# A graph kernel: key stage with one stored copy and digits per fetch, count stage with 125-value comparisons and joins in twos

### What does this kernel compute?

```python
h = jnp.maximum(_layernorm(x, axis=-1), 0.0)
# layer 0
msg = h[src] + edge_attr_64
agg_sum = segment_sum(msg, dst, 3125)
deg = segment_sum(ones, dst, 3125)
h0 = (1.0 + eps[0]) * h + agg_sum / maximum(deg, 1.0)[:, None]
h0 = relu(_batchnorm(h0 @ W1 + b1, gamma1, beta1))
x = x + relu(_batchnorm(h0 @ W2 + b2, gamma2, beta2))
# layer 1, three of these in a row on relu(layernorm(x)), the last added to x with its residual
norm = -dinv[row] * dinv[col]
Tx1 = segment_sum(norm[:, None] * Tx0[col], row, 3125); out = Tx0 @ W[0] + Tx1 @ W[1]
for k in range(2, 6): Tx2 = 2 * segment_sum(norm[:, None] * Tx1[col], row, 3125) - Tx0; out += Tx2 @ W[k]; ...
```

### What was edited?

In the key stage the keys are stored once, as a flat list, and gathered at any element. The halo of each partition's keys is gone, and so are the eight overlapping copies. The row counts come from a coarse comparison (blocks of 625 nodes) and a fine one inside the block, joined by 32 matmuls; constants come from VectorE and not GpSimd; x is loaded behind the edges. Each gathered piece is split into digits, turned and copied by itself. The relu and the fp16 parts of h move into the count stage's first tiles. In the count stage the one-hot rows have 125 values instead of 128, the offsets of the edge features are made on ScalarE (four instructions for each tile), and the means of two tiles are joined together, in the odd tile.

```diff
-    full, rest, HALO = E // EPP, E % EPP, W - ROW
...
         def _(sp):
-            sp.dma_start(tiles3(b.xa[:, :], D), A.x.rearrange("(i p) c -> p i c", p=T)).then_inc(x_in, 16)
             sp.wait_ge(key_made, 1)
-            store_keys(sp, 0)
-            sp.wait_ge(h_made, G)
-            sp.dma_start(b.h_dram, b.xca[:, :]).then_inc(h_stored, 16)
-            for j in range(NB):
-                sp.wait_ge(gathered[j], 16)
+            sp.dma_start(b.key_dram.rearrange("(p c) -> p c", c=EPP), b.keyf[:, :]).then_inc(key_stored, 16)
...
-            wide_nw = NW + PADN
-            for r in range(RPP):
-                nc.vector.tensor_scalar(b.before[:, r * wide_nw:(r + 1) * wide_nw], b.windex[:, :],
-                                        b.rowend[:, r:r + 1], None, ALU.is_gt).then_inc(before_made, 1)
+            nc.vector.tensor_tensor(tiles3(b.heq[:, :], NB), wide(b.rhi[:, :], NB),
+                                    steps[:, 0:NB, 0].unsqueeze(1).broadcast_to([P, s.RPP, NB]), ALU.is_equal)
...
+            for rows in rows_of:
+                k0, kn = rows[0] // 2, len(rows) // 2
+                nc.vector.tensor_tensor(lower[:, k0:k0 + kn], steps[:, 0:T, :].unsqueeze(1).broadcast_to([P, kn, T, 2]),
+                                        tiles3(b.rlo[:, :], 2)[:, k0:k0 + kn, :].unsqueeze(2).broadcast_to([P, kn, T, 2]),
+                                        ALU.is_gt).then_inc(before_made, 1)
...
             for j in range(NB):
+                cols = slice(j * W, (j + 1) * W)
+                kw, md, lod, m16, l16 = (t[0:T, cols] for t in (b.kw, b.md, b.lod, b.m16, b.l16))
                 dve.wait_ge(gathered[j], 16)
...
+                link(nc.vector.tensor_scalar(kw, kw, b.wkey0[0:T, j:j + 1], float(-T), ALU.subtract, ALU.max))
+                link(nc.vector.tensor_scalar(md, kw, float(T * P), 1.0 / T, ALU.min, ALU.mult))
+                nc.vector.tensor_scalar(m16, md, MAGIC, MAGIC, ALU.add, ALU.subtract).then_inc(digits_made, 1)
...
+def relu_tiles(nc, s, b, act, hw, tiles):
+    act.wait_ge(hw.scales_made, 1)
+    for i in tiles:
+        cols = slice(i * s.D, (i + 1) * s.D)
+        nc.scalar.activation(b.xca[:, cols], b.xa[:, cols], ACT.Relu, bias=b.sta[:, i:i + 1],
+                             scale=b.sta[:, 3 * s.G + i:3 * s.G + i + 1]).then_inc(hw.h_made, 1)
...
         def compare(to, at, blocks):
-            nc_to = to[:, 0:blocks * 2 * P * 2].rearrange("p (w t r h) -> p w t r h", h=2, r=P, t=2)
+            nc_to = to[:, 0:blocks * 2 * T * 2].rearrange("p (w t r h) -> p w t r h", h=2, r=T, t=2)
...
-        def targets(i, odd, pair):
-            dve.wait_ge(dk_in[odd], 16 * NF * (pair + 1))
-            nc.vector.scalar_tensor_tensor(b.rel[:, :], dk[odd][:, :], b.tfirst[:, ds(i, 1)], b.goff[:, :],
-                                           ALU.subtract, ALU.subtract).then_inc(q.rel_made, 1)
...
-                if joins and g == 2:
-                    join_sums(nc, s, b, dve, i - 2, q)
+                if g == 0 and isinstance(i, int) and i == 1:
+                    lower_parts(nc, s, b, dve, hw)
+                if joined is not None and g == 2:
+                    pair_sums(joined, 2)
...
         with dve.Fori(1, (G - 1) // 2) as pair:
-            tile(2 * pair, 0, pair)
-            tile(2 * pair + 1, 1, pair)
+            tile(2 * pair, 0)
+            tile(2 * pair + 1, 1, pair - 1)
...
+        pe.wait_ge(hw.lower_made, 1)
         with pe.Fori(0, (G - 1) // 2) as pair:
             next_tile(2 * pair, 1, pair)
...
+        def targets(i, odd, pair):
+            act.wait_ge(dk_in[odd], 16 * NF * (pair + 1))
+            for j, n in enumerate(FC):
+                cols = slice(FAT[j], FAT[j] + n)
+                last = nc.scalar.activation(b.rel[:, cols], dk[odd][:, cols], ACT.Identity,
+                                            bias=b.nfirst[:, ds(i * NF + j, 1)])
+            last.then_inc(q.rel_made, 1)
...
+                if g == 3 and more:
+                    next_targets(j + 2, odd, pair + 1)
+            stage_sums(nc, s, b, act, j, odd, q, joined)
...
         start_counts(act, q)
+        targets(0, 0, 0)
         for g in range(NG):
             move_group(0, 0, g)
+            if g == 3:
+                next_targets(1, 1, 0)
+            relu_tiles(nc, s, b, act, hw, chunks_at(g, G))
+        upper_parts(nc, s, b, act, hw)
```

More of the change, by code:

```diff
@@ L145, in place @@
     W = WROWS * ROW
[L146 to L150, removed]
+    fx0_at = c_at - 2 * FN * D * 4
+    run(digits, c_at, [
+        ("dsti", P, s.EPP, I32), ("srci", P, s.EPP, I32), ("keyf", P, s.EPP, F32),
+        ("lolt", P, s.RPP * T, F16), ("onest", P, T, F16), ("heq", P, s.RPP * s.NB, F16), ("hlt", P, s.RPP * s.NB, F16),
+        ("hsum", P, s.NB, F16), ("rhi", P, s.RPP, F16), ("rlo", P, s.RPP, F16), ("rowmax", P, s.RPP, F32),
+        ("rowend", P, s.RPP, F32)])
+    run(c_at, top, [
+        ("lanes", P, 1, F32), ("rowidx", P, s.NB, I32), ("row0", P, s.NB, F32), ("wkey0", P, s.NB, F32),
         ("kw", P, s.NB * W, F32), ("md", P, s.NB * W, F32), ("lod", P, s.NB * W, F32),
@@ L245, in keys_phase, with load_edges, copy_digits @@
     var_a, std_a = sem("var_a"), sem("std_a")
-    dve_own, pool_own = sem("dve_own_a"), sem("pool_own_a")
+    dve_own = sem("dve_own_a")
     ps = b.ps
[L249 to L259, removed]
-        for j in range(NB):
[L261 to L265, removed]
+    PIECES = 4
+    rows_of = [range(c * s.RPP // PIECES, (c + 1) * s.RPP // PIECES) for c in range(PIECES)]
+    lower = b.lolt[:, :].rearrange("p (r t h) -> p r t h", t=T, h=2)
+    def load_edges(engine, edge, tile, landed):
+        rows = edge[0:full * EPP].rearrange("(p c) -> p c", c=EPP)
+        engine.dma_start(tile[0:LATE, :], rows[0:LATE, :]).then_inc(landed, 16)
+        engine.dma_start(tile[LATE:full, :], rows[LATE:, :]).then_inc(landed, 16)
+        tail = edge[full * EPP:E].rearrange("(p c) -> p c", p=1)
+        engine.dma_start(tile[full:full + 1, 0:rest], tail).then_inc(landed, 16)
+    def copy_digits(engine, j):
+        for t in range(2):
+            view = b.digits[:, :].rearrange("p (i w t h) -> p i w t h", h=HALF, w=WT, t=2)
+            to = view[:, j * s.TB:(j + 1) * s.TB, :, t, :]
+            at = (2 + j) * BANK + t * HALF * P
+            digit = ps[:, at:at + HALF * P].rearrange("p (h c) -> p h c", h=HALF)[:, :, 0:T]
+            engine.activation(to, digit.rearrange("p h (i w) -> p i w h", w=WT), ACT.Copy).then_inc(ms_copied, 1)
     with nc.Block() as block:
@@ L269, in _ @@
         def _(sp):
-            sp.dma_start(tiles3(b.xa[:, :], D), A.x.rearrange("(i p) c -> p i c", p=T)).then_inc(x_in, 16)
             sp.wait_ge(key_made, 1)
-            store_keys(sp, 0)
-            sp.wait_ge(h_made, G)
-            sp.dma_start(b.h_dram, b.xca[:, :]).then_inc(h_stored, 16)
-            for j in range(NB):
-                sp.wait_ge(gathered[j], 16)
+            sp.dma_start(b.key_dram.rearrange("(p c) -> p c", c=EPP), b.keyf[:, :]).then_inc(key_stored, 16)
             sp.wait_ge(row0_summed, 1)
+            sp.wait_ge(key_stored, 16)
@@ L297, in _ @@
[L297 to L312, removed]
+            nc.gpsimd.iota(b.lanes[:, :], [[0, 1]], base=0, channel_multiplier=1,
+                           allow_small_or_imprecise_dtypes=True).then_inc(lanes_made, 1)
@@ L321, in _ @@
                 load_targets(pool, s, b, A, i, i, q)
-            for j in range(NB):
-                pool.wait_ge(gathered[j], 16)
         @block.tensor
         def _(pe):
-            pe.wait_ge(ones_made, 2)
-            for r in range(RPP):
[L330 to L339, removed]
+            pe.wait_ge(consts_made, 1)
+            for c, rows in enumerate(rows_of):
+                pe.wait_ge(before_made, c + 1)
+                for r in rows:
+                    nc.tensor.matmul(ps[0:T, 0:NB], lower[:, r // 2, :, r % 2], b.heq[:, r * NB:(r + 1) * NB],
+                                     start=(r == 0), stop=False)
+            nc.tensor.matmul(ps[0:T, 0:NB], b.onest[:, :], b.hsum[:, :], start=False, stop=True).then_inc(row0_summed, 1)
+            pe.wait_ge(ident_made, 2)
             pe.wait_ge(rows_made, 2)
@@ L349, in _ @@
             last.then_inc(firsts_made, 1)
[L350 to L356, removed]
+            for j in range(NB):
+                for t, digit in enumerate((b.m16, b.l16)):
+                    pe.wait_ge(digits_made, 2 * j + t + 1)
+                    for h in range(HALF):
+                        at = (2 + j) * BANK + (t * HALF + h) * P
+                        q0 = (j * HALF + h) * P
+                        last = nc.tensor.matmul(ps[:, at:at + T], digit[0:T, q0:q0 + P], b.ident16[0:T, 0:T],
+                                                start=True, stop=True)
                 last.then_inc(turned, 1)
-            pe.wait_ge(counted, 1)
-            nc.tensor.matmul(ps[0:1, 0:2], b.onec[:, :], b.cnt[:, :], start=True,
+            pe.wait_ge(counted, 2)
```

(189 more changed lines are left out.)

201 lines of the change are left out of this document (93 added, 108 removed).

### What does the profiler show before the change?

The page is one execution under the profiler, slowest core; times in us unless marked ns, Lnnn a source line. Parts: engine busy times, 40 slices in busy tenths (PEclk is TensorE's granted clock), DMA queues, the critical chain, the costliest instruction groups (busy, mean ns, idle before and its releaser), DMA issues.

```text
span 953.2 us, 24578 instructions
## 1 busy us (share of the span) xinstructions
PE 850.4 (89%) x8964; PEld 534.7 (56%) x8964; DVE 687.3 (72%) x1593; ACT 300.4 (32%) x699; POOL 81.6 (9%) x162
## 2 busy tenths in 40 slices
PE   2258888888888889999999999999999999999997
PEld 1247777777777456455455554554555545555554
DVE  4889999999995366666666766666667666676664
ACT  0446776767676532211111121111111221111111
POOL 3511222222110200000000000000000000000000
PEclk9999999999999566999999999999999999999999
DMA  6254544545451300000000000000000000000001
GB/s 220 80 177 149 157 150 141 166 137 170 126 174 46 64 2 2 1 1 1 1 1 1 1 1 1 1 1 2 1 1 1 1 1 1 1 1 1 1 6 29
DMA packets 34145, 48.11 MB, mean 50 GB/s; under 512 B 15991, under 2 KB 20443, under 8 KB 34082
## 3 DMA queue, kind: packets, MB, share of 16 engines
q1 hardware_dynamic: 27298, 42.25, 13.8%
q0 software_dynamic: 4224, 1.90, 1.7%
q10 hardware_dynamic: 2560, 3.10, 1.0%
HBM read 41.44 MB, written 5.79 MB: 50 GB/s over the span
## 4 chain that ended last, share of the span: by engine, by line
PE 59%; DVE 1%; ACT 1%; issue 1%
PE ps L1293 51%; PE ps L1276 4%; PE ps L1311 3%; PE ps L979 1%; DVE sum L1489 1%; ACT other L1412 0%; ACT hN L1399 0%; ACT bB L1399 0%; DVE ua L1549 0%; DVE ua L1527 0%; DVE hc L1552 0%; ACT hTp L1387 0%
## 5 line engine op out<-in xcount | busy, mean ns | idle before, releaser
L1293 PE MATMUL ps<-C,vs 125*128 125x500 f16 (+1 forms) x2625 | 516.5, 352 | 0.0
L1293 PEld LDWEIGHTS ps<-C,vs 125*128 125x128 f16 x2625 | 240.3, 98 | 239.3 <-issue 2.2
L1412 ACT ACTIVATE other<-ps 64x250 f32<-64x250 f32 (+1 forms) x195 | 71.4, 366 | 428.5 <-PE ps L1293 427.4
L658 DVE TENSOR_TENSOR hot<-digits,iotas 128x2560 f16<-128x2560 f16 x125 | 185.0, 1482 | 11.1 <-PE ps L725 8.5
L1489 DVE TENSOR_TENSOR sum<-ps,other 64x250 f32<-64x250 f32 (+1 forms) x195 | 79.0, 405 | 124.7 <-ACT other L1412 122.5
L725 PE MATMUL ps<-hot 128*128 128x125 f16 x1250 | 95.7, 222 | 29.3 <-DVE hot L658 28.3
L773 ACT ACTIVATE C<-ps 125x625 f32 (+1 forms) x125 | 90.0, 721 | 65.5 <-PE ps L725 64.0
L725 PEld LDWEIGHTS ps<-hot 128*128 128x128 f16 x1250 | 76.6, 99 | 41.3 <-ACT C L773 23.5
L512 ACT ACTIVATE C<-ps 125x500 f32 (+3 forms) x175 | 88.5, 540 | 16.8 <-PE ps L492 16.8
L486 PE MATMUL ps<-hs,C 125*128 125x129 f16 x625 | 70.4, 222 | 15.9 <-ACT stageh L519 15.5
L598 POOL DMA_DIRECT2D dk<-in_dst_dram x100 | 54.5, 545 | 172.1 <-issue 172.1
(11 more groups left out here) (177 smaller groups left out, 632.3 us busy)
## 6 DMA issues: line engine op xcount, KB each, us to landing
fx<-in_edge_attr_dram SPq DMA_DIRECT2D x50, 352.0 KB, 3.5
fx<-in_edge_attr_dram SPq DMA_DIRECT2D x25, 384.0 KB, 3.8
fx<-in_edge_attr_dram SPq DMA_DIRECT2D x25, 320.0 KB, 3.6
key_dram<-keyf SPq DMA_DIRECT2D x4, 512.0 KB, 9.0
key_dram<-keyf ACTq DMA_DIRECT2D x4, 512.0 KB, 7.9
dk<-in_dst_dram POOLq DMA_DIRECT2D x50, 5.5 KB, 3.2
xa<-in_x_dram SPq DMA_DIRECT2D x1, 781.2 KB
h_dram<-xca SPq DMA_DIRECT2D x1, 781.2 KB
```

Of the source, the lines that this page charges most:

```text
L658: return nc.vector.tensor_tensor(nc_to, digit.unsqueeze(3).broadcast_to([P, blocks, 2, P, HALF]), both_iotas.unsqueeze(1).broadcast_to([P, ...
L1293: last = nc.tensor.matmul(ps[:, at:at + kn * T], source[:, k * 2 * D:(k + 1) * 2 * D], b.C[:, k * s.NP + k0 * T:k * s.NP + (k0 + kn) * T], ...
L1412: last = nc.scalar.activation(other[n % 2][to_row:to_row + D, 0:w], ps[row:row + D, at + k * T:at + k * T + w], ACT.Copy)
```

### What were the times without the change?

| what | before |
| --- | --- |
| time, median of 3 runs (lowest to highest) | 954.07 us (954.07 to 957.13) |
| the profiled execution's own time, and its span | 954.94 us, 953.2 us |
| busy share of the span: PE, DVE, ACT, POOL | 89%, 72%, 32%, 9% |
| key stage: relu of the 25 tiles on ACT (L383) | 6.08 us, from 37.63 us on |
| key stage: upper parts on ACT (L385), lower parts on DVE (L454) | 1.56 us, 1.82 us |
| key stage: key store landing (SPq, ACTq), eight transfers of 512.0 KB | 9.0 us, 7.9 us |
| count stage: the five small DVE instructions that join one tile (L535, L536, L544, L545, L552), mean ns | 218, 145, 216, 154, 247 |
| count stage, 100 to 280 us: PE idle before L486, put down to ACT's staged sums (L519) | 11.5 us |

### Did it help?

New time over old: 1.0326, so slower.

| what | before | after |
| --- | --- | --- |
| time, median | 954.07 us | 986.26 us (984.53 to 987.72, 4 runs) |
| ratio to before, 95% interval | 1 | 1.0326 [1.0307, 1.0345] |
| the profiled execution's own time, and its span | 954.94 us, 953.2 us | 985.67 us, 983.8 us |
| first count comparison starts | 54.55 us | 39.56 us |
| from there to the staged features of tile 2 | 35.28 us | 51.25 us |

The last three rows split the count stage at the start of ScalarE's copy of a tile's feature sums ("staged features": at 89.83 and 284.64 us before, 90.81 and 317.94 us after). The key stage gave 15.0 us. The start of the count stage took back 16.0 and its loop 32.3, which is 3.23 us for each pair of tiles.

What follows compares the result with a forecast made beforehand. The prediction took VectorE, busy 96.93 of 100 us, to bound a tile of the count loop. Key stage, start of the count stage and loop summed as 954 - 17 + 5 - 15 = 927 us, range 917 to 940.

Steps and rivals of the forecast that it cites:

- The key stage: Before the first count comparison: keys at about 9 us, first gather at 15 to 16, count start at about 37, 17 us gained.
- The start of the count stage: First count tile: ScalarE finishes relu and upper part between the moves, TensorE waits for the lower part, about 5 us lost.
- The step that failed: Count loop: VectorE bounds a tile of about 9.7 us; its shorter work gives 0.65 us per tile, 15 us over 23 tiles.
- the 0.8 us summed: VectorE's savings per count tile: offsets 0.255 us, five times 2560-to-2500 elements about 0.17, half the joins about 0.4.
- 0.4 was counted: Count loop: VectorE loses half the joins, about 0.4 us per tile.
- The wait for the lower parts of h: First count tile: TensorE waits for the lower part before tile 1, within the about 5 us lost there.
- The way to slower that was named: Comparison at 1.25 ns per element: 3.1 us instead of 1.48, 125 of them add 200 us, about 1130 us; slower: chance 0.04.

### Why was the prediction wrong?

The forecast was 927 us, 27 us faster; the kernel became 32 us slower, 986.26 us.

**The main cause: joining two tiles at a time, with staging tiles for one pair only, makes ScalarE wait for VectorE once in every pair.** VectorE joins a pair in the last three groups of the odd tile that follows it, and ScalarE needs the same staging tiles again in the second group of that same tile. So ScalarE waits about 3.4 us, 11 times, 37.8 us in all; TensorE runs out of room for turned blocks, VectorE out of free one-hot slots, and behind the wait TensorE is granted its lower clock for a while (0.51 from 205.5 to 208 us, 0.95 on average from 100 to 200 us, 1.00 before). A pair of tiles takes 22.71 us against 19.48 before. Of these 3.23 us the lower clock is a part: the 88 feature matmuls alone take 1.01 us longer in the stretch behind the wait than at the full clock. With a second pair of staging tiles for the feature sums and the rest of the change kept, the kernel took 949.54 us; the kernel before with the joins in twos alone took 993.35 us, against 954.74. Before, each tile was joined by itself, the even tile of a pair one tile earlier than now, and its staging tile was always free in time. The Trainium skill, page "Trainium Architecture — The Big Picture", section "What this means for kernel authors", says that the engines are independent processors, and that work on one does not block work on another unless a semaphore is put between them. This trace agrees: at 200.41 us ScalarE stood still for 3.42 us, until VectorE's means raised the semaphore that counts joined sums.

**The step that failed: that VectorE's work bounds a tile, so that 0.8 us less of it gives 0.65 us per tile, 15 us over 23 tiles.** The forecast took the joins as a sum of instruction times. That sum did shrink (five instructions for a pair, 1.19 us with the means of after, against 1.96 us for two tiles before), but the joins also free the staging tiles, and when they do so was not followed. The code told it: ScalarE's copy waits for all earlier pairs to be joined, and the join stands in the odd tile. In place of the 15 us gained, the ten pairs measured lost 32.3 us.

**The size of that gain was wrong too.** With the wait taken away a pair takes 19.20 us: 0.14 us less per tile than before and not 0.65. First, VectorE lost less work than the 0.8 us summed: between 100 and 280 us it was busy 174.4 us before and is busy 166.6 us with the second pair of staging tiles, 0.55 us less per tile. Instructions of one engine overlap, and a sum of their times counts the overlap twice: in the timelines the joins push VectorE's next comparisons back by 0.57 us for a tile before and by 0.75 us for a pair after, a saving of 0.2 us per tile where 0.4 was counted. The first of the three steps of a join shows it, 0.20 us before and 0.27 us for two tiles after:

```profile
80.21 0.22 DVE L535 TENSOR_TENSOR stageh<-stageh 125x64 f32<-125x64 f32 x1
80.35 0.15 DVE L536 TENSOR_SCALAR rdeg<-stageh 125x1 f32<-125x1 f32 x1
80.41 1.48 DVE L658 TENSOR_TENSOR hot<-digits,iotas 128x2560 f16<-128x2560 f16 x1
```

```profile
87.21 0.28 DVE L721 TENSOR_TENSOR stageh<-stageh 125x128 f32<-125x128 f32 x1
87.42 0.16 DVE L722 TENSOR_SCALAR rdeg<-stageh 125x2 f32<-125x2 f32 x1
87.48 1.45 DVE L679 TENSOR_TENSOR hot<-digits,iotas 128x2500 f16<-128x2500 f16 x1
```

Second, VectorE waits more: 13.4 us of these 180 for TensorE, against 5.6 before, while TensorE waits 12.0 us for VectorE's rows and 12.2 us for ScalarE's staged sums (16.0 and 11.5 before). The forecast knew of the wait for staged sums, and took only 0.15 us per tile off for it and for ScalarE's new work. The offsets on ScalarE do not set the pace: with the second pair of staging tiles a pair takes 19.20 us with them on ScalarE and on VectorE alike, and VectorE waits for TensorE either way (13.4 and 10.1 us). Which link of the loop between TensorE, ScalarE and VectorE sets those 19.20 us was not isolated.

**The start of the count stage: forecast 5 us lost, measured 16.0.** Of it 3.5 us are the first of the loop's waits. The wait for the lower parts of h held as forecast, 6.75 us of TensorE; VectorE, which makes them, waits 6.53 us for ScalarE's upper parts. What was missed is GpSimd: it waits 24.5 us for the store of h before it loads the edge targets of tile 2, so ScalarE stands 6.42 us for them. With the staging wait gone, loading them ahead took the time from 949.54 to 943.49 us; with the staging wait left in, the same edit gave 984.51 us, which can't be told from 986.26. With the staging wait gone and the loads ahead, 41.9 us pass from the first comparison to the staged features of tile 2, against 35.28 before: the 6.6 us left are near the 5 forecast.

**The key stage: forecast 17 us gained, measured 15.0.** The mechanism held: keys at 8.12 us, gathers from 16.90 us, digits handled under the gathers. A 2.54 us wait of VectorE for ScalarE's squares among the gathered pieces was not foreseen.

**The way to slower that was named (125-value rows thrown out of the comparison's fast form, 1130 us) did not happen:** 1453 ns for 2500 elements, 1482 ns for 2560 before. The kernel did become slower, by a way that was not named.

In sum, from the start of the span to the last join: 15.0 us won in the key stage, 16.0 lost at the start of the count stage, 32.3 lost in its loop, 0.2 won at its end, 33.1 us lost. What follows is 2.5 us shorter in the trace of after; why was not looked into.

### What carries over to other kernels?

When work is batched to save instructions, ask first which buffers it frees and who waits for them. Here the batch of two held the even tile's staging tile for one tile longer, past the point where the next pair needs it; a second pair of staging tiles was worth 36.7 us, where the batch was to save 0.4 us per tile, some 9 us over 23 tiles. Joining the pair at an earlier point in place of a second set was not tried. An engine that is busy 96.93 of 100 us need not give back what its work shrinks by: here 0.55 us less work per tile brought 0.14 us, and the rest became waiting. Work saved is better read from the starts of the instructions behind it than from a sum of mean times. When data is moved to a new place in the program, look at all that its engine issues behind the new wait: one wait of GpSimd for a store held up loads that had nothing to do with it.

### What did the runs show of the hardware?

A wait of 3.4 us on ScalarE cost more than idle time. TensorE, which then waits 2.14 us until ScalarE has copied turned blocks away, is granted 0.51 of its clock (the 1.2 GHz level) in the stretch behind it, and the same 88 matmuls take 2.55 us there and 1.54 us at the full clock; in the loop without the wait the granted clock is 1.00 between 100 and 200 us. The four small ScalarE instructions for the offsets (about 11 elements in a row, 315 ns each on average, 0.9 us for the four as they overlap) cost ScalarE more than the one instruction on VectorE (255 ns) that they replace; with the second pair of staging tiles a pair took 19.20 us with either.
